# Working on pairs of tiles in the first two stages of a three-layer graph kernel

### What does this kernel compute?

```python
h = relu(layernorm(x))
inv_deg = 1 / maximum(segment_sum(1, dst), 1)
for l in range(3):                                  # GraphSAGE
    agg = segment_sum(h[src], dst) * inv_deg
    h = leaky_relu(agg @ Wl[l].T + b[l] + h @ Wr[l].T, 0.01)
x = x + h
h = relu(layernorm(x)) @ W                          # attention
e = leaky_relu((h @ att_src)[src] + (h @ att_dst)[dst], 0.2)
alpha = segment_softmax(e, dst)                     # here src and dst hold one more loop per node
out = x + segment_sum(h[src] * alpha, dst) + bias
```

### Which lines change?

In stages one and two every step handles two tiles. One PSUM bank of 512 columns holds what two banks of 256 held; the add of the own features, the multiplication by the inverse degree, both dense matmuls, the bias, the leaky ReLU, the copies of the turned tiles, and each load and store become one operation for two tiles. The gathers (417 per stage), the masks, the mask matmuls and the transposes stay one by one; the masks of two tiles now stand behind each other. The rings: own features and layer outputs 8 tiles (was 7), sums 6 (was 4), turned outputs 6 (was 4), inverse degrees still 4. In steps of two tiles TensorE's offsets are 0, -4, -10 tiles, ScalarE's last store is at -14. Stage three still works tile by tile, but loads own features and inverse degrees in pairs. The diff, without buffer layout, semaphore names and the edits that only follow from them:

```diff
@@ -45,7 +45,10 @@
 DEEP = 12
 GRING = UNROLL // SG
 NRING = 6
-OWN = 7
+OWN = 8
+AGG = 6
+TURN = 6
+PAIRS = NG // 2
 NT = -(-N // P)
 NE = -(-E // P)
 TAIL_T = N - (NT - 1) * P
...
@@ -100,6 +105,22 @@
 
     for t in range(NG + late):
         body(Step(None, t))
+
+
+def pair_steps(late, body):
+
+    for p in range(PAIRS + late):
+        body(Step(None, 2 * p))
+
+
+def pairs_in(slot, ring):
+
+    return len(range(slot // 2, PAIRS, ring // 2))
+
+
+def ahead_pairs(s, d):
+
+    return [s.at(2 * k) for k in range(d + 1)] if s.t == 0 else [s.at(2 * d)]
 
 
...
@@ -394,13 +415,43 @@
             if ph == 1:
                 eng.wait_ge(S["oc_a"], g.t + 1)
             else:
-                eng.wait_ge(S[f"ol{g.v}"], 16 * ((ph - 2) * (NG // OWN) + g.uses(OWN) + 1))
+                eng.wait_ge(S[f"ol{g.v // 2}"], 16 * ((ph - 2) * pairs_in(g.v, OWN) + g.uses(OWN) + 1))
+
+        def inv_there(eng, g, ph):
+
+            eng.wait_ge(S[f"il{g.r // 2}"], 16 * ((ph - 1) * pairs_in(g.r, RING) + g.uses(RING) + 1))
+
+        def turned_out(eng, ph):
+
+            for v in range(0, OWN, 2):
+                wait(eng, S[f"sq{v // 2}"], 16 * min(ph - 1, LAYERS - 1) * pairs_in(v, OWN))
+
+        def rows_out(eng, ph):
+
+            for h in range(0, TURN, 2):
+                wait(eng, S[f"nh{h // 2}"], 16 * min(ph - 1, LAYERS - 1) * pairs_in(h, TURN))
 
...
+
+        def two_tiles(a, t):
+
+            return a[t * TILE:(t + 2) * TILE, :].rearrange("(i p j) d -> p i (j d)", i=2, j=2)
+
+        def two_turned(a, t):
+
+            return a[t * P:(t + 2) * P, :].rearrange("(i p) e -> p i e", i=2)
+
+        def flat(a):
+
+            return a.rearrange("p i e -> p (i e)")
+
+        def joined(a):
+
+            return a.rearrange("p i j d -> p i (j d)")
 
         def kept(ph, t, ring):
...
             for ph in range(1, LAYERS + 1):
-                for v in range(OWN):
-                    wait(eng, S[f"sq{v}"], 16 * (ph - 1) * (NG // OWN))
+                turned_out(eng, ph)
 
                 def load(g):
 
                     if ph > 1:
-                        wait(eng, S["dense_done"], kept(ph, g.t, OWN))
-                        eng.dma_start(own_t[:, g.v, :], turned[(ph - 1) % 2][g.t * P:(g.t + 1) * P, :]
-                                      ).then_inc(S[f"ol{g.v}"], 16)
-                    wait(eng, S["t_v"], kept(ph, g.t, RING))
-                    eng.dma_start(inv_b[:, g.r, :], inv_d[g.t, :].partition_broadcast(P)
-                                  ).then_inc(S[f"il{g.r}"], 16)
-
-                def phase(s):
-                    for g in ahead(s, 5):
+                        wait(eng, S["dense_done"], kept(ph, g.t + 1, OWN))
+                        eng.dma_start(own_t[:, g.v:g.v + 2, :], two_turned(turned[(ph - 1) % 2], g.t)
+                                      ).then_inc(S[f"ol{g.v // 2}"], 16)
+                    wait(eng, S["t_v"], kept(ph, g.t + 1, RING))
+                    eng.dma_start(flat(inv_b[:, g.r:g.r + 2, :]),
+                                  inv_d[g.t:g.t + 2, :].rearrange("t e -> (t e)").partition_broadcast(P)
+                                  ).then_inc(S[f"il{g.r // 2}"], 16)
+
+                def two(s):
+                    for g in ahead_pairs(s, 2):
                         if ph == 1 and g.there:
-                            wait(eng, S["ot_done"], g.t - RING + 1)
-                            eng.dma_start(xin[:, g.r, :, :], pair_rows(tab[0], g.t)).then_inc(S[f"x_ld{g.r}"], 16)
+                            wait(eng, S["ot_done"], g.t + 2 - RING)
+                            eng.dma_start(joined(xin[:, g.r:g.r + 2, :, :]), two_tiles(tab[0], g.t)
+                                          ).then_inc(S[f"xp{g.r // 2}"], 16)
                     if ph == 1 and s.t == 0:
                         eng.wait_ge(S["deg_v"], 1)
                         eng.dma_start(inv_d[:, :].rearrange("(u q) e -> u (q e)", q=2),
                                       deg[:, :, :].rearrange("u q e -> u (q e)")).then_inc(S["inv_st"], 16)
                         eng.wait_ge(S["inv_st"], 16)
-                    for g in ahead(s, 2):
+                    for g in ahead_pairs(s, 1):
                         if g.there:
                             load(g)
+
+                def phase_3(s):
+                    for g in ahead(s, 2):
+                        if g.there and g.t % 2 == 0:
+                            load(g)
...
+                if ph < LAYERS:
+                    pair_steps(0, two)
+                else:
                     eng.wait_ge(S["oc_a"], NG)
-                steps(eng, 6 if ph == LAYERS else 0, phase)
+                    steps(eng, 6, phase_3)
 
             for r in range(RING):
-                eng.wait_ge(S[f"st{r}"], 16 * (LAYERS * NG // RING))
+                eng.wait_ge(S[f"st{r}"], 16 * (NG // RING))
+            rows_out(eng, LAYERS)
+            turned_out(eng, LAYERS)
...
@@ -693,51 +756,48 @@
                                        bias=nmr[:, g.b, j:j + 1], scale=rstd[:, g.b, j:j + 1])
                 a.then_inc(S["h_a"], 1)
...
-
             for ph in range(1, LAYERS):
                 ka = (ph - 1) * NG
 
-                def phase(s):
-                    for o in ahead(s, 2):
+                def two(s):
+                    o = s.at(-14)
+                    if o.there:
+                        eng.wait_ge(S["n_cp"], ka + o.t + 2)
+                        eng.dma_start(two_tiles(tab[ph % 2], o.t), joined(new_h[:, o.h:o.h + 2, :, :])
+                                      ).then_inc(S[f"nh{o.h // 2}"], 16)
+                    for o in ahead_pairs(s, 1):
                         if ph == 1 and o.there:
 
-                            eng.wait_ge(S["ot_done"], o.t + 1)
-                            wait(eng, S["dense_done"], o.t - OWN + 1)
-                            eng.activation(own_t[:, o.v, :].rearrange("p (n j) -> p j n", j=2),
-                                           pair(ps_own[o.b], D, D), ACT.Copy).then_inc(S["oc_a"], 1)
-                    o = s.at(-4)
+                            eng.wait_ge(S["ot_done"], o.t + 2)
+                            wait(eng, S["dense_done"], o.t + 2 - OWN)
+                            eng.activation(own_t[:, o.v:o.v + 2, :].rearrange("p i (n j) -> p i j n", j=2),
+                                           ps_own[o.t // 2 % 2][:, :].rearrange("p (i j n) -> p i j n", i=2, j=2),
+                                           ACT.Copy).then_inc(S["oc_a"], 2)
+                    o = s.at(-6)
                     if o.there:
 
-                        eng.wait_ge(S["dense_done"], ka + o.t + 1)
-                        wait(eng, S["tr_done"], kept(ph, o.t, OWN))
-                        wait(eng, S[f"sq{o.v}"], 16 * ((ph - 1) * (NG // OWN) + o.uses(OWN)))
-                        eng.activation(new_t[:, o.v, :], ps_zz[ph][o.t % len(ps_zz[ph])][:, 0:TILE], ACT.Identity,
-                                       bias=b_col[:, ph - 1:ph]).then_inc(S["z_a"], 1)
-                    o = s.at(-8)
+                        eng.wait_ge(S["dense_done"], ka + o.t + 2)
+                        wait(eng, S["tr_done"], kept(ph, o.t + 1, OWN))
+                        wait(eng, S[f"sq{o.v // 2}"], 16 * ((ph - 1) * pairs_in(o.v, OWN) + o.uses(OWN)))
+                        eng.activation(flat(new_t[:, o.v:o.v + 2, :]), ps_zz[ph][o.t // 2 % len(ps_zz[ph])][:, :],
+                                       ACT.Identity, bias=b_col[:, ph - 1:ph]).then_inc(S["z_a"], 2)
+                    o = s.at(-12)
                     if o.there:
 
-                        eng.wait_ge(S["tr_done"], ka + o.t + 1)
-                        wait(eng, S[f"st{o.r}"], 16 * ((ph - 1) * (NG // RING) + o.uses(RING)))
-                        eng.activation(new_h[:, o.r, :, :], pair(ps_n[o.b], D, D), ACT.Copy).then_inc(S["n_cp"], 1)
-                        store_t(o, ph, S["l_v"])
-                    if s.at(-9).there:
-                        store_h(s.at(-9), ph, S["n_cp"])
-                steps(eng, 9, phase)
+                        eng.wait_ge(S["tr_done"], ka + o.t + 2)
+                        wait(eng, S[f"nh{o.h // 2}"], 16 * ((ph - 1) * pairs_in(o.h, TURN) + o.uses(TURN)))
+                        eng.activation(new_h[:, o.h:o.h + 2, :, :].rearrange("p i j d -> p (i j d)"),
+                                       ps_n[o.t // 2 % 2][:, :], ACT.Copy).then_inc(S["n_cp"], 2)
+                    o = s.at(-10)
+                    if o.there:
+                        eng.wait_ge(S["l_v"], ka + o.t + 2)
+                        eng.dma_start(two_turned(turned[ph % 2], o.t), new_t[:, o.v:o.v + 2, :]
...
@@ -845,9 +905,12 @@
             def sums(s, ph):
 
                 eng.wait_ge(S["mask_done"], (ph - 1) * NG + s.t + 1)
-                wait(eng, S["sum_v"], kept(ph, s.t, len(ps_agg[ph])))
+                bank_of, nb = (s.t, len(ps_agg[ph])) if ph == LAYERS else (s.t // 2, len(ps_agg[ph]))
```

(187 more changed lines are left out.)

2 lines of the change are left out of this document (removed).

### What did one profiled run look like?

How to read it: one execution, slowest core, us unless ns; L and a number is a source line. 1 busy time by engine, 2 the same in 40 slices (tenths; PEclk the granted TensorE clock), 3 DMA queues, 4 the chain that set the end, 5 groups by cost and what they waited for, 6 DMA issues and landing times. The chain is left out here.

```text
span 2583.3 us, 51088 instructions
## 1 busy us (share of the span) xinstructions
PE 1880.3 (73%) x12376; PEld 1655.3 (64%) x12376; DVE 1980.3 (77%) x8223; ACT 1395.2 (54%) x3711; POOL 1750.2 (68%) x1706
## 2 busy tenths in 40 slices
PE   0000888888887777777876999999999566766666
PEld 0000777777776666667765888888888456655555
DVE  7988666565654555555555999999999599999999
ACT  4695344343432222222222666666667688888887
POOL 2003777777775777777775777777772677777775
PEclk9999999999997999999998999999999698899999
DMA  6685787777886788788876898998997577777776
GB/s 209 212 302 183 224 242 230 226 236 223 239 234 178 224 233 230 230 234 229 236 224 187 253 262 261 263 263 261 263 261 218 142 195 190 189 191 194 185 192 168
DMA packets 597894, 576.03 MB, mean 223 GB/s; under 512 B 80647, under 2 KB 558509, under 8 KB 597568
## 3 DMA queue, kind: packets, MB, share of 16 engines
q1 hardware_dynamic: 402272, 337.58, 44.0%
q0 software_dynamic: 54208, 105.85, 18.7%
q10 hardware_dynamic: 141120, 129.32, 14.6%
HBM read 372.40 MB, written 207.75 MB: 225 GB/s over the span
## 5 line engine op out<-in xcount | busy, mean ns | idle before, releaser
L635 POOL DMA_INDIRECT rows<-tab,idx x1251 | 1308.3, 1046 | 515.5 <-issue 375.0
L853 PE MATMUL bank<-mask,rows 128*128 128x128 f32 (+1 forms) x3528 | 651.3, 322 | 252.0 <-DMA rows<-tab,idx 230.3
L853 PEld LDWEIGHTS bank<-mask,rows 128*128 128x128 f32 x3528 | 552.0, 197 | 324.7 <-issue 214.3
L1269 DVE TENSOR_TENSOR sage<-bank,sage 128x256 f32<-128x256 f32 x588 | 247.7, 421 | 473.0 <-PE bank L853 470.9
L635 POOL DMA_INDIRECT rows<-tab_c,idx x417 | 421.1, 1010 | 184.1 <-issue 115.6
L723 ACT ACTIVATE sage<-bank,b_col 128x256 f32<-128x256 f32 x392 | 186.0, 474 | 661.8 <-PE bank L879 661.3
L1249 DVE TENSOR_SCALAR mask<-iota,dcol 128x256 f32<-128x256 f32 (+1 forms) x1251 | 406.0, 356 | 0.1
L954 PE MATMUL bank<-ident,mask 128*128 128x128 f32 x784 | 145.1, 314 | 192.4 <-ACT mask L783 191.7
L1280 DVE SCALAR_TENSOR_TENSOR sage<-sage 128x256 f32<-128x256 f32 x588 | 243.8, 415 | 4.6 <-ACT sage L723 4.6
L1275 DVE TENSOR_TENSOR sage<-sage 128x256 f32<-128x256 f32 x588 | 244.1, 415 | 2.2 <-DMA sage<-inv_d 1.9
L878 PE MATMUL bank<-sage,wcat 128*128 128x256 f32 x784 | 242.0, 391 | 0.0
(11 more groups left out here) (220 smaller groups left out, 3294.4 us busy)
## 6 DMA issues: line engine op xcount, KB each, us to landing
sage<-inv_d SPq DMA_DIRECT2D x588, 128.0 KB
turned<-sage ACTq DMA_DIRECT2D x392, 128.0 KB
tab<-sage ACTq DMA_DIRECT2D x392, 128.0 KB
sage<-turned SPq DMA_DIRECT2D x392, 128.0 KB
tab_c<-sage ACTq DMA_DIRECT2D x196, 132.0 KB
own_w<-tab_c SPq DMA_DIRECT2D x196, 132.0 KB, 2.6
tab<-sage SPq DMA_DIRECT2D x49, 512.0 KB, 3.5
xin<-tab SPq DMA_DIRECT2D x196, 128.0 KB
```

The costliest lines, as they stand in the source:

```text
L635: eng.indirect_dma_start(out=rows[:, s.win[w], 0:width], out_offset=None, in_=table, in_offset=bass.IndirectOffsetOnAxis(ap=idx[:, s.w + w ...
L853: m = eng.matmul(to[:, a:b], rows[:, s.win[w], 0:D], mask[:, s.mw[w], c:c + b - a], start=(w == 1), stop=(w == 2))
L1269: eng.tensor_tensor(agg_t[:, o.r, :], ps[:, 0:TILE], own_t[:, o.v, :], ALU.add).then_inc(S["sum_v"], 1)
```

### How fast was the old version?

| | |
|---|---|
| median of 3 runs | 2584.78 us |
| profiled execution, its own time | 2585.0 us |
| its span in the profile | 2583.3 us |
| busy: TensorE matmul, VectorE, GpSimd, ScalarE | 1880.3, 1980.3, 1750.2, 1395.2 us |
| mean DMA rate | 223 GB/s |
| mean granted TensorE clock | 0.953 |

### Did it help?

Change in run time: +1.8%.

The changed kernel takes 2628.15 us (median of 8 runs, 2624.8 to 2633.3), the kernel before 2583.35 us beside it (median of 8 runs). The ratio is 1.0177, with a 95% interval of 1.0165 to 1.0189: 45 us slower.

The account below looks back on a forecast made before the run. The prediction took GpSimd's gathers to bound stages one and two, with their bodies and stage three unchanged and two drains together 2 us shorter: 2584.8 - 2 = 2583 us, range 2569 to 2593 us.

Parts of the forecast that it names:

- the gathers of GpSimd set the length of stages one and two: Stages one and two: 417 gathers at 1.35 us take 563 us of each stage, whatever the other engines do.
- the change touches no gather: Stages one and two: the work removed is all on engines that wait for gathers, so savings become more idle time.
- the bodies of the stages therefore keep their length: Stages one and two before their drains: no change in length expected, as GpSimd's gathers bound them.
- The slower side I named: Gathers of stages one and two: six-mask bursts and 256 KB transfers stretch them 1% (11 us), giving 2597 us; slower 0.18.
- The 46 ns above 1.00 us in the mean gather: Gathers of stages one and two: fewer VectorE operations may shorten them, by 46 ns times 834, at most 38 us.
- the faster side: Stages one and two: fewer VectorE operations may shorten gathers over 1.00 us, at most 38 us; faster by over 0.2% 0.28.
- the drains at the stage ends: GpSimd's idle until last stores land, 15.41 and 16.39 us: each 3 us less to 2 us more, likeliest 1 less.

### Why was the prediction wrong?

I had forecast 2583 us (2569 to 2593), no change; it became 2628.15 us, 1.8% slower.

- **Right: the gathers of GpSimd set the length of stages one and two.** The issue time between them is 0.30 us before and after, and the changed kernel's loss of 45 us is found in their durations (36.1 us) and in the two stage ends (7.8 us); the two profiled executions differ by 39.8 us in all, as the rest of the kernel was 4 us shorter in the second.
- **Wrong, and the step that failed: that the change touches no gather, and that the bodies of the stages therefore keep their length.** The change left the gathers' instructions alone but not their durations. The main cause of the slowdown is that VectorE's multiplication by the inverse degree and its leaky ReLU, which read two tensors in SBUF each, hold up a gather that starts while they run, and that for a pair of tiles each holds it longer: 0.68 us instead of 0.41 us. 834 gathers took 903.74 us instead of 867.68 us. With these two operations cut in halves and a mask put between the halves, all else in pairs, the kernel took 2579.71 us, its gathers 859.24 us. With the same halves side by side it took 2622.34 us and its gathers 904.68 us; with each operation in quarters side by side, 2646.26 us and 925.16 us.
- **Why half as many operations cost more.** A gather loses the time from 0.13 us after its start to the end of the hold. If gathers start at any moment alike, a hold of length L costs about (L - 0.13)^2 / 2 divided by the 1.3 us between gathers: an estimate of (0.28^2) / 2.6 = 0.030 us for 0.41 us and (0.55^2) / 2.6 = 0.116 us for 0.68 us, nearly four times for half as many operations. Over two stages that is 784 x 0.030 = 24 us before and 392 x 0.116 = 46 us after. Counted in the two traces it was 22.0 and 61.4 us: more after than the estimate, as the holds also joined at times (12 of the 83 stretched gathers that began under a multiplication waited for the leaky ReLU too, 0.6 us more each) and the leaky ReLU stretched 98 gathers instead of 28.
- **The slower side I named was the right place with the wrong cause.** I gave it 11 us in longer gathers, from six masks in a row and transfers of 256 KB, and 2597 us in all, which lay outside my own range. With transfers of 128 KB put back the kernel took 2630.99 us and the gathers 909.62 us; with masks and transfers of pairs kept and the two operations replaced by multiplications with ones, which read one tensor and take 0.47 us, it took 2576.93 us and the gathers 856.03 us. So neither brought the added stretch. Whether it is the second input or the length that makes the two operations costly, this kernel does not tell, as it changed both. Masks do hold gathers, by 0.14 us at most where one stood alone, but the gathers that began under a mask lost less after the change (2.3 us) than before (5.6 us).
- **The 46 ns above 1.00 us in the mean gather were a clue that I used for the faster side alone.** They are a mean over three stages; in the two stages at hand they were 40 ns, 33.7 us for 834 gathers and not 38. I took fewer VectorE operations for fewer disturbances. The way to read them was to lay the long gathers beside the VectorE operation at their start: the one of 1.25 us in the kernel before began 0.03 us into a multiplication and was longer by what was left of it 0.13 us later.
- **Wrong: the drains at the stage ends.** I expected 1 us less for each; they became 4.4 and 3.4 us longer. The trace of the first shows where 1.4 us of it arose: the last mask matmuls began 4.6 us after the last gather's start instead of 3.2 us, behind dense matmuls of 512 columns that TensorE ran at a lower granted clock (0.79 in this stretch of 8 us, so in part at 1.2 instead of 2.4 GHz, after idling for 4.25 us): two of them took 1.92 us there and 1.02 us 5.6 us later. For the rest I have only the argument that a pair passes the remaining steps as a whole. In the kernel with the halves apart the idle times were 18.09 and 20.03 us, 6.3 us more than before in sum, which is why its shorter gathers (8.4 us less) bring it only 3 us. No run isolated the parts of the drain.

The Trainium skill, page "SBUF — State Buffer", section "Who interferes with whom", says that a VectorE instruction with two SBUF inputs contends with a GpSimd instruction that reads SBUF, and that whoever comes first has the shared port for its whole instruction while the other is blocked. By that rule, the traces agree: a gather (it reads its indices from SBUF) of 1.51 us stands beside a multiplication that ends 0.64 us after its start, and none of the 92 gathers begun under the add, whose other input is in PSUM, was longer than 1.01 us. The same section tells of a probe in which a tensor_tensor operation did not stall a DMA that GpSimd issues, and infers why; the gathers here were stalled by one (by 0.51 us in that case), and the measurement decides.

### What carries over to other kernels?

When GpSimd's indirect DMAs set the pace, joining VectorE operations with two SBUF inputs is not free even if VectorE idles: look at the gathers' longest durations and at what VectorE runs at their start. Keep such operations short and put operations that hold the gathers little or not at all (here the masks, or operations that read PSUM) between them; cutting them without parting them gains nothing. Changing the order within a step was worth 43 us here (2622.34 to 2579.71 us).

### What did the runs show of the hardware?

- A gather's wait is not ended by the end of one VectorE operation when the next one of the kind follows with nothing between: eight operations of 128 columns held one gather for 1.56 us, to the end of the row.
- A semaphore wait that is already met, between two such operations, sometimes lets the gather in. Between multiplication and leaky ReLU it did so for all 82 gathers stretched under a multiplication in the kernel before and for 71 of 83 in the changed one; between the halves it took the stretch from 70.7 to 57.2 us. What decides is open.
- Operations with one SBUF input and a pointer scalar hold gathers too, under a condition. In the kernel before, 69 gathers that began under a mask (256 columns, 0.35 us) were stretched, all but one by 0.14 us at most, and in all but one the hold ended with the mask that ran at the gather's start, also where another mask followed. Of the masks that ran on for over 0.15 us, those that had begun 0.09 us or more before the gather held it and those under 0.07 us did not; the gather at 790.18 us in the changed kernel, 0.07 us into a mask, was not held. The multiplication by ones (512 columns, 0.47 us) did the same: it held the 66 gathers that began 0.09 us or more into it, by 0.25 us at most, and none of the 22 that began within its first 0.04 us. An operation with two SBUF inputs already held gathers that began 0.03 us into it, as at 836.39 us.
- A gather can be held near its end as well. In the kernel with multiplications by ones, 47 gathers that began under a mask were longer by 4.6 us in sum and ended 0.12 us after such a multiplication, which in 45 of them had begun 0.44 to 0.53 us after the gather.
- The hold goes both ways. Of the 94 masks that took over 0.42 us in stages one and two of the kernel before (up to 0.59 us instead of 0.35 us), 88 ended 0.08 to 0.10 us after the end of a gather. These runs show no cost of it.
